# Result banks of the second feed-forward in turn, last block in halves, and output projections one step earlier

### What does this kernel compute?

```python
x = x + attn_a(layernorm(x), Wq, Wk, Wv, Wo)
x = x + ffn(layernorm(x), wi, wo, lora_A, lora_B, top_idx, top_val)
x = x + attn_b(layernorm(x), Wq, Wkv_down, Wk_up, Wv_up, Wo)   # softmax(q k^T * scale) v, then @ Wo.T
x = x + ffn(layernorm(x), wi, wo, lora_A, lora_B, top_idx, top_val)
# ffn: sum over 2 experts of top_val[e] * relu(h @ (wi + B_e A_e).T) @ wo.T
```

### Which lines change?

The second feed-forward's results go to banks 0 and 4 in turn instead of bank 0 alone, and a block's first down product waits for the result before the previous one. The last block's result is made in two halves in banks 4 and 5, each added and stored by itself. The last block's output projection goes to bank 5 instead of 4 and waits for all four tiles of its input at once; the last transposes go to bank 3 instead of 4. The output projections of blocks 0 to 2 stand at steps 111, 112 and 124 instead of 112, 113 and 125.

```diff
-        OUTB, TURN4 = (6, 7, 6, 4), (6, 7, 4, 4)
+        YB2 = 0, 4
+        OUTB, TURN4 = (6, 7, 6, SB), (6, 7, YB2[1], OB)
...
-        OUT_STEPS, TURN_STEPS = (STEPS - 16, STEPS - 15, STEPS - 3), (STEPS - 9, STEPS - 7)
+        OUT_STEPS, TURN_STEPS = (STEPS - 17, STEPS - 16, STEPS - 4), (STEPS - 9, STEPS - 7)
+
+        def result_bank(n):
+            return YB if n < NB else YB2[n % 2]
...
+        PARTS_OUT = [(b * TB, (b + 1) * TB) for b in range(NB - 1)] + [(TT - TB, TT - TB // 2), (TT - TB // 2, TT)]
...
-            for b in range(NB):
-                sp.wait_ge(s_xf, NB + b + 1)
-                sp.dma_start(nat(out)[:, b * TB:(b + 1) * TB, :], x[:, b * TB:(b + 1) * TB, :]).then_inc(s_out, 16)
-            sp.wait_ge(s_out, 16 * NB)
+            for n, (t0, t1) in enumerate(PARTS_OUT):
+                sp.wait_ge(s_xf, NB + n + 1)
+                sp.dma_start(nat(out)[:, t0:t1, :], x[:, t0:t1, :]).then_inc(s_out, 16)
+            sp.wait_ge(s_out, 16 * len(PARTS_OUT))
...
             def add_result(n):
-                dve.tensor_tensor(xs, ps[:, YB, :], xs, ALU.add).then_inc(s_xf, 1)
+                dve.tensor_tensor(xs, ps[:, result_bank(n), :], xs, ALU.add).then_inc(s_xf, 1)
...
+            def add_last_result():
+                for k, (t0, t1) in enumerate(PARTS_OUT[-2:]):
+                    xs = x[:, t0:t1, :].rearrange("p a b -> p (a b)")
+                    at = (t0 - TT + TB) * P
+                    dve.wait_ge(s_dn, 2 * ITEMS + k)
+                    dve.tensor_tensor(xs, ps[:, (YB2[1], SB)[k], at:at + TB // 2 * P], xs, ALU.add).then_inc(s_xf, 1)
...
-            add_result(2 * NB - 1)
+            add_last_result()
...
             def down(i):
+                n = i // FT
                 if ft == 0 and i:
-                    pe.wait_ge(s_xf, i // FT)
+                    pe.wait_ge(s_xf, n if n <= NB else n - 1)
+                if i == ITEMS + FT:
+                    pe.wait_ge(s_hl, NB + 3)
                 for t in range(TB):
-                    last = mm(ps[:, YB, t * P:(t + 1) * P], r[i // ITEMS][:, ft, t * P:(t + 1) * P], wo[:, ft, :],
-                              start=(ft == 0 and t == 0), stop=(ft == FT - 1), skip_group_check=True)
+                    half = n == 2 * NB - 1 and t >= TB // 2
+                    last = mm(ps[:, SB if half else result_bank(n), t * P:(t + 1) * P], r[i // ITEMS][:, ft, t * P:(t + 1) * P], wo[:, ft, :],
+                              start=(ft == 0 and t == (TB // 2 if half else 0)), stop=(ft == FT - 1),
+                              skip_group_check=True)
+                    if i == 2 * ITEMS - 1 and t == TB // 2 - 1:
+                        last.then_inc(s_dn, 1)
                 last.then_inc(s_dn, 1)
...
             def attention_out(b):
                 if b == NB - 1:
-                    pe.wait_ge(s_hl, NB + b)
+                    pe.wait_ge(s_oL, TB)
                 pe.wait_ge(s_oT, NB + min(b, NB - 2) + 1)
                 for t in range(b * TB, (b + 1) * TB):
-                    if b == NB - 1:
-                        pe.wait_ge(s_oL, t % TB + 1)
```

### What did one profiled run look like?

How to read it: one execution, slowest core, us unless ns; L and a number is a source line. 1 busy time by engine, 2 the same in 40 slices (tenths; PEclk the granted TensorE clock), 3 DMA queues, 4 the chain that set the end, 5 groups by cost and what they waited for, 6 DMA issues and landing times.

```text
span 548.7 us, 16204 instructions
## 1 busy us (share of the span) xinstructions
PE 517.3 (94%) x6826; PEld 269.1 (49%) x6826; DVE 431.9 (79%) x782; ACT 365.4 (67%) x700; POOL 398.9 (73%) x197
## 2 busy tenths in 40 slices
PE   7889987879999999999999999999999999889797
PEld 7656643433444544554454355445445535333575
DVE  5567688999888788888878888887888853987743
ACT  4466534438777677777867677786777777786353
POOL 4105439906999999999999999999999997830110
PEclk9999999999999999999999999999999999999999
DMA  7000213830000031004002200400310040040011
GB/s 193 2 1 1 51 44 94 194 81 2 4 3 4 3 15 13 2 3 23 4 3 9 17 4 3 23 2 3 17 11 4 2 23 4 2 20 2 1 39 38
DMA packets 20778, 13.23 MB, mean 24 GB/s; under 512 B 9986, under 2 KB 18434, under 8 KB 20706
## 3 DMA queue, kind: packets, MB, share of 16 engines
q1 hardware_dynamic: 17810, 8.53, 12.5%
q0 software_dynamic: 1504, 2.82, 2.2%
q10 hardware_dynamic: 1392, 0.85, 0.6%
HBM read 2.59 MB, written 1.05 MB: 7 GB/s over the span
## 4 chain that ended last, share of the span: by engine, by line
PE 51%; POOL 20%; DVE 15%; ACT 4%; issue 3%; SPq 2%; DMA 2%; ACTq 0%; POOLq 0%; DVEq 0%
PE ps L1065 21%; PE ps L1158 11%; POOL bsum L445 11%; POOL bsum L441 6%; DVE mpart L807 5%; PE ps L983 5%; DVE mpart L809 4%; PE ps L995 4%; POOL wide L401 3%; PE ps L1175 3%; PE ps L1179 2%; ACT prob L579 1%; SPq L337 1%; PE ps L1001 1%; ACT prob L485 1%
## 5 line engine op out<-in xcount | busy, mean ns | idle before, releaser
L809 DVE TENSOR_REDUCE mpart<-ps 128x1 f32<-128x512 f32 (+1 forms) x442 | 277.5, 690 | 47.2 <-PE ps L1065 39.5
L579 ACT ACTIVATE prob<-ps 128x512 f32<-128x512 f32 x512 | 266.6, 610 | 55.6 <-PE ps L1065 54.7
L445 POOL TENSOR_TENSOR bsum<-bsum,prob 128x1696 f32<-128x1696 f32 x56 | 213.1, 3806 | 8.0
L1065 PE MATMUL ps<-Qs,Ks 98*32 98x512 f16 x2048 | 179.0, 379 | 0.6 <-ACT V L566 0.2
L1065 PE MATMUL ps<-Ks,Qs 96*32 96x512 f16 x1744 | 158.8, 379 | 1.7 <-DVE mpart L809 1.0
L1158 PE MATMUL ps<-prob,V 128*32 128x512 f32 x1024 | 134.1, 592 | 0.3 <-ACT prob L579 0.3
L441 POOL TENSOR_TENSOR bsum<-prob 128x1696 f32<-128x1696 f32 x28 | 106.7, 3811 | 19.0 <-ACT prob L579 19.0
L1065 PEld LDWEIGHTS ps<-Qs,Ks 98*32 98x32 f16 x2048 | 61.0, 96 | 64.1 <-ACT prob L579 34.8
L401 POOL TENSOR_SCALAR wide<-x,rstd,shift 128x128 f32<-128x128 f32 x40 | 31.5, 800 | 83.0 <-DVE shift L677 83.0
L1065 PEld LDWEIGHTS ps<-Ks,Qs 96*32 96x32 f16 x1744 | 51.4, 95 | 72.8 <-DVE mpart L809 32.0
L1158 PEld LDWEIGHTS ps<-prob,V 128*32 128x32 f32 x1024 | 34.0, 110 | 24.6 <-issue 2.6
(11 more groups left out here) (120 smaller groups left out, 390.9 us busy)
## 6 DMA issues: line engine op xcount, KB each, us to landing
rcol<-osum SPq DMA_DIRECT2D x112, 2.0 KB, 1.8
orec<-orow SPq DMA_DIRECT2D x28, 64.0 KB, 5.7
x<-x_in SPq DMA_DIRECT2D x4, 256.0 KB, 5.0
Ks<-prob SPq DMA_DIRECT2D x32, 32.0 KB, 1.9
out<-x SPq DMA_DIRECT2D x4, 256.0 KB, 2.3
Ks<-prob POOLq DMA_DIRECT2D x6, 128.0 KB, 4.4
Ks<-prob SPq DMA_DIRECT2D x6, 128.0 KB, 4.5
Qs<-prob SPq DMA_DIRECT2D x6, 128.0 KB, 4.7
```

Source lines behind the costliest of these rows:

```text
L445: gp.tensor_tensor(total, total, gp_part(prob[:, s0 + n, :]), ALU.add).then_inc(s_add, 1)
L579: act.activation(prob[:, step % NP, j * BK:(j + 1) * BK], ps[:, ring_of_score(e), :], ACT.Exp, scale=SCALE).then_inc(s_p, 1)
L809: dve.reduce_max(mpart[:, col, j:j + 1], src.rearrange("p a b -> p (a b)"), axis=AX).then_inc(s_maxed, 1)
L1065: last = mm(ps[j * HD:(j + 1) * HD, bank, :], rows[:, j * HD:(j + 1) * HD], columns, start=True, stop=True)
```

### How long did it take before?

| what | before |
|---|---|
| time, median of 3 runs | 551.2 us (550.64 to 551.81) |
| the profiled execution: its time, and its span in the profile | 550.56 us, 548.7 us |
| TensorE busy with matmuls | 517.3 us (94%) |
| VectorE busy | 431.9 us (79%) |
| ScalarE busy | 365.4 us (67%) |
| GpSimd busy | 398.9 us (73%) |
| last down product, by the chain of waits | from 544.14 us |

### What was expected?

TensorE, in program order, was taken to bound the second feed-forward apart from two waits. Gains of 3.1 + 0.35 = 3.45 us, with zero for the earlier projections and last store, gave 547.7 us, range 546.1 to 549.9.

### What happened to the run time?

The edit saved 0.73% of the run time.

The changed kernel took 547.15 us (median, 546.25 to 548.76), the kernel before 551.5 us (550.64 to 552.72) in the same comparison: a ratio of 0.9927 with a 95% interval of 0.9912 to 0.9943, so 3.1 to 4.9 us less. The profiled execution took 546.83 us with a span of 545.0 us, 3.7 us less than the 548.7 us of before. Lines behind the inserted code have new numbers: `down` is L1014 (was L995), `attention_out` L1216 (L1196), the add of a result L715 (L707), the add of the projection L873 (L858), the halves' add L724.

What follows compares the result with a forecast made beforehand.

Steps and rivals of the forecast that it cites:

- the forecast for it: Head of the second feed-forward: both TensorE waits vanish, second down product at about 521.0 instead of 524.2, gaining about 3.1 us.
- the two waits are in series and both count: Before block 1's first down product: TensorE idles 1.31 us, then 1.83 us more; the change takes both away.
- the gain stays: Second feed-forward: about 3.1 us gained by the second down product remains, as TensorE is busy until the last hidden product.
- The order worked out for the stretch: Second feed-forward's head: projection at about 515.2, block 1's first down product ready by 516.5, second at about 521.0.
- the 524.2 us: Second feed-forward: time given for the second down product in the kernel before, against about 521.0 after.
- a half-sized add behind the last matmul: Kernel end: with halves only a half-sized add follows the last matmul, about 0.35 us less.
- the shorter last store: Kernel end: counted as nothing, because a second store must be issued.
- the three projections moved one step earlier would count zero: Attention steps: earlier projections waited only for issue and should displace the same work, so zero gain.
- The danger named in the forecast: Attention steps: projections ahead of GpSimd's divisions starve ScalarE, two 3 us stalls, about 553.7 us; chance of slower 0.06.
- The sum of the terms: Whole kernel: 3.1 us from the waits plus 0.35 us from the halved last add, 3.45 us.

### Why was the prediction right, and where one term was not?

The forecast was 547.7 us, and 547.15 us were measured. The main cause of the gain is that TensorE no longer waits twice for VectorE at the head of the second feed-forward: 1.31 us in front of the last block's output projection, whose bank VectorE still had to read, and 1.83 us in front of block 1's first down product, whose only result bank VectorE still had to read. VectorE came to the first of these reads only at 515.82 us, after it had itself waited 1.11 us for ScalarE's copy, and to the second at 520.91 us, behind the add and the statistics that the projection releases. From the last exponential to the start of the last down product it took 43.89 us before and 40.72 us after, 3.17 us less; the forecast for it was 3.1 us.

- That the two waits are in series and both count held. With the projection's wait for VectorE's split of the transposes alone put back, that stretch took 42.33 us and the kernel 548.87 us; with the single result bank alone put back, it took 42.28 us and the kernel 549.68 us. Each undoes half, and the halves add up to the 3.17 us.
- That the gain stays held. The order worked out for the stretch put the projection at 515.2 us and the second down product at about 521.0 us; they came at 515.18 and 520.83 us. From there TensorE is busy up to the last hidden product, so an earlier start is an earlier end. The second down product now waits 0.21 us for VectorE's combine. One time was read from another view: the 524.2 us that the forecast gave the second down product of before is from the chain of waits (524.17 us), the timeline has 524.00 us, and by the timeline alone the order worked out gave 3.0 us, against 3.17 us measured.
- The Trainium skill, Perfetto Trace Analysis, section Matmuls, says that independent groups of matmuls should rotate through PSUM banks so that reading one out overlaps the next group's matmuls. This case agrees at one of the three turns between blocks, where the single bank alone cost 1.56 us. At the two later turns TensorE had no such wait even with one bank, as VectorE's add began 0.04 us behind the last write and took 0.69 us, less than the hidden product of 1.3 us that TensorE does before the next write. At the first turn a hidden product and the projection lay between as well; the bank came free late there because VectorE's order put other work first, so that its add began 4.08 us behind the last write (520.91 against 516.83 us, with the single bank put back).
- At the end the forecast sized one term too large and put another at nothing. It counted 0.35 us for a half-sized add behind the last matmul and nothing for the shorter last store, since a second store has to be issued. The adds gave 0.27 us, because a half-sized add took 0.42 us and not half of 0.69 us. But the store was worth more than the add: from the end of the last add to the end of the span it was 2.67 us with one 256 KB store and 2.31 us with two of 128 KB, 0.36 us less, as the first store goes out while the second add runs and only half the bytes are left for the last one. Together the halves bring 0.63 us (4.56 to 3.93 us); with the last result made whole again, in one execution, it was 4.64 us. The error of 0.28 us is small beside the whole.
- The Trainium skill, DMA: Bandwidth & Descriptors, section Latency and other measured facts, puts most of a DMA's fixed cost of about 2 us down to the receipt from the target memory. The trace agrees that most of the time to landing doesn't go with the bytes: half of them took 1.9 us in place of 2.3 us. What the rest is spent on, no run here shows.
- That the three projections moved one step earlier would count zero held in the sum, not in its reason. With them put back alone the kernel took 547.02 us, no measurable difference from 547.15 us. But they did not simply displace the same work. In the changed kernel VectorE added the first of them to x 2.0 us earlier (456.94 against 458.93 us) and came to the sums of the last chunk's exponentials 0.7 us earlier (466.99 against 467.67 us), and the third projection now waited 0.98 us for GpSimd's division. TensorE's wait for the first of these sums was 0.69 us instead of 1.91 us, but the change is not shown to be the reason: in three executions of variants whose instructions are the same up to there it was 0.78, 1.35 and 1.95 us. The last exponential ended 0.10 us later. The danger named in the forecast, projections ahead of their divisions, was thus there once and for 1 us, not twice for 3 us.

The sum of the terms was 3.45 us. By the two traces it is 3.17 us for the waits and 0.63 us for the end, less the 0.10 us, so 3.7 us, which is the difference of the spans (548.7 to 545.0 us). By the medians the gain was 4.35 us (551.5 to 547.15 us, 3.1 to 4.9 us by the interval); the 0.65 us beyond the traces lie within that interval, and no run assigns them to a cause.

### What carries over to other kernels?

When an in-order engine waits twice within a few microseconds on one other engine, replay both engines' orders with the durations of the rows, as waits in series add up and a wait removed alone moves only its own part. A second bank pays where the reading engine comes to the bank late, because its own order puts other work first, and not where it reads right behind the last write while the writing engine has other work; look at each turn for itself. At the very end of a kernel, cut the last add and the last store into parts: here the store's shorter tail (0.36 us) was worth more than the add's (0.27 us).

### What did the runs show of the hardware?

Executions of one kernel differed by up to 2.6 us (547.88 to 550.52 us with the projection's wait for the split put back), and part of it goes with TensorE's clock. Of the six runs of the changed kernel, the two with a mean granted clock of 0.996 had spans of 546.0 and 547.0 us, the four with 0.999 or 1.000 had 544.4 to 545.7 us. In the traces of the four experiments the granted clock fell to 0.50 once ahead of the attention steps, within 84 to 90 us in two and within 118 to 122 us in two; in the kernels before and after it stayed at 1.00 there. At 61 us these four were within 0.2 us of the kernel after; at 123 us, where the exponentials begin, they were 1.5 to 1.6 us behind it, and 1.2 to 1.4 us of that was left at 450 us.

Later there is a second case. With only the earlier projections put back, TensorE waited 2.36 us for a sum near the end of the steps, and the granted clock fell around the end of that wait (476.64 us). Its table of stretches; columns: stretch, its length, busy time of PE, PEld, DVE, ACT and POOL with instructions, granted clock, DMA share, GB/s.

```profile
474.00:476.00 2.00, 0.27 (x4) 0.00 (x0) 1.90 (x2) 0.92 (x2) 2.00 (x2) 1.00 0.00 0
476.00:478.00 2.00, 1.36 (x8) 0.43 (x12) 1.97 (x4) 0.00 (x0) 2.00 (x2) 0.73 0.00 0
478.00:480.00 2.00, 2.00 (x24) 1.27 (x20) 1.25 (x2) 1.21 (x3) 2.00 (x3) 0.50 0.04 3
480.00:482.00 2.00, 2.00 (x23) 0.72 (x13) 2.00 (x1) 1.49 (x4) 2.00 (x2) 0.91 0.16 15
```

The granted clock was 0.50, the lower level of 1.2 GHz, for some microseconds, and the wave of eight sum matmuls behind the wait took 1.69 us where it took 1.06 us in the kernel after. With the last result whole the same wait was 1.95 us and the clock fell to 0.50 too; in the kernel before it was 1.91 us and the clock stayed at 1.00. So a wait of TensorE could cost more than its length, and whether it did was not the same in every execution. What this second fall cost by the end of the steps is open: the execution with the last result whole was 4.2 us behind the kernel after at 480 us and only 1.8 us at the table load, and the one with the wait for the split put back, without a second fall, was 2.1 us behind there.

How late that sum begins goes back to GpSimd in the changed kernel and the experiments. In all six traces TensorE's sum began 10.4 us behind the end of VectorE's first small add on the statistics of the projections. That add took 0.17 us in the kernel before, where GpSimd had ended its sum of exponentials at 463.67 us, and 1.48 us in the kernel after, where VectorE came to it while that sum still ran. The first two lines are from the kernel before, the others from the kernel after.

```profile
455.93 7.74 POOL L445 TENSOR_TENSOR bsum<-bsum,prob 128x1696 f32<-128x1696 f32 x2
464.38 0.17 DVE L659 TENSOR_TENSOR mean<-stats 128x8 f32<-128x8 f32 x1
...
456.08 7.76 POOL L453 TENSOR_TENSOR bsum<-bsum,prob 128x1696 f32<-128x1696 f32 x2
462.39 1.48 DVE L667 TENSOR_TENSOR mean<-stats 128x8 f32<-128x8 f32 x1
```

In the kernel after and in all four experiments this add lasted from 0.63 to 2.74 us and ended 0.03 us behind the end of GpSimd's sum, though its wait in the kernel is for VectorE's own statistics alone, and the profile counts the time as busy. VectorE's add of the projection just before it in the kernel after, which reads one operand from PSUM, took 0.69 us while the same sum ran, as it did elsewhere. What holds the small add no run shows. It took back about 1.3 us of the 2.0 us that VectorE had gained by the earlier projections.
